# Delta stage: output projection behind the four query projections, gated product behind the second masked copies

## The chip, the cores and the metric

The kernel runs on one core of one Trainium2 chip. The metric is the device time of one execution in microseconds (us). Before the change the median of three runs is 2842.39 us (2831.28 to 2855.82).

## The reference

The program is a two-layer decoder over 64 sequences of 64 tokens with 128 channels: self attention, cross attention and a routed feed-forward in layer 0; a gated delta rule, a stabilised gated attention and a second routed feed-forward in layer 1. The change touches only the gated delta rule. Its core, per token and head, is

```
s = s * alpha[..., None]
pred = jnp.einsum('bhk,bhkv->bhv', kt, s)
s = s + (beta * kt)[..., None] * (vt - pred)[:, :, None, :]
out = jnp.einsum('bhk,bhkv->bhv', qt, s)
```

and what follows it is

```
y = y * jax.lax.rsqrt(jnp.mean(y * y, axis=-1, keepdims=True) + EPS) * head_norm_w
gate = jax.nn.sigmoid(jax.nn.silu(x @ Wu1 + bu1) @ Wu2 + bu2)
y = x + y @ Wo * gate
z = _rms(y, ff_norm_w)
y = y + jax.nn.silu(z @ Wff1) * (z @ Wff3) @ Wff2
```

The product `y @ Wo` is the output projection that is moved, and its product with the gate is the gated product that is moved.

## The kernel before, in words

The 64 sequences are handled as eight groups (0 to 7) of eight sequences, 512 tokens each. Heads go in four pairs (`hp` 0 to 3). Instead of stepping through the tokens, the delta stage builds for every sequence and head a 64x64 triangular system and inverts it in levels: `diag` and `products` (levels 0 to 5) make the entries on TensorE, `masked` copies them out of PSUM under a mask on VectorE (its stage is the products' level plus one), `scale` rescales keys and queries with the decays (VectorE, and GpSimd for its part), and `ax` and `xw` (levels 1 to 5) refine the inverse on TensorE with ScalarE copying results out.

Each engine has its own list of instructions, written out by hand in a loop over `it`, and works through it strictly in order. In round `it` three groups are in flight: the **core** of group `it`, the **front** of group `it+1` (the key, query and decay projections `f_kq`, `f_al` and what follows them), and the **tail** of group `it-1` (`t_ss`, `t_rms`, `o_normed`, the output projection `t_wo`, the gated product `t_gated`, `t_y`, then the feed-forward `t_zz`, `t_ff`, `t_dn`). The change acts in rounds 1 to 7: rounds 1 to 6 have core, front and tail; round 7 has no front, so no projections of a next group. Round 8 is a tail alone.

All front and tail matmuls share PSUM banks 6 and 7. The list `FILLS` (L1999 to L2024) says in which order they take them in turn; `fill` makes TensorE wait until the result two places earlier has been read. So the list must name the fills in the order in which TensorE's program comes to them. Before the change the output projection stands between the fourth key projection and the first query projection. The second query projection therefore takes the bank of the output projection, and waits until `t_gated` on VectorE has read it (`wo_rd`).

The core's products use banks 0 to 3, in two pairs. `pair_free` (L2203) makes the products of head pair `hp` wait for the masked copy two head pairs earlier (`masked`): the products of level 1 for head pair 2 wait for the masked copy of stage 2, head pair 0, and those for head pair 3 wait for that of head pair 1.

Lines to know: `f_kq` L2130, `f_al` L2136, `t_wo` L2175, `products` L2231, `ax` L2246 and L2255, `xw` L2277 on TensorE; `masked` L2695, `scale` L2717 and L2719, `first_inverse` L2725 and L2728, `t_gated` L2757, `t_y` L2764 to L2773, `f_al` L2801 on VectorE; ScalarE's copy of keys and queries L2449.

Of the kernel before, what the change touches and what calls it, by code (L numbers as in the profile page):

```python
# [59 lines left out]
def build(nc, x, ctxT, ctx_tok, small, const, cmask, cmaskT, lmask, sel, norm_sel, w_self, w_cross, w_moe0, w_delta, w_moe1, b2, out,):  # L60
    with ExitStack() as top:
# [1933 lines left out]
        def delta():  # L1995
# [4 lines left out]
            for it in range(-2, NG + 1):  # L2000
                def has(kind, g, *js):
                    if 0 <= g < NG:
                        FILLS.extend((kind, g, j) for j in (js or (0,)))
                has("ss", it - 1, 0, 1, 2, 3)
                has("k", it + 1, 0, 1, 2, 3)
                has("wo", it - 1)
                has("q", it + 1, 0, 1, 2, 3)
                has("al", it + 1, 0, 1, 2, 3)
                has("zz", it - 1)
                has("nrm", it + 1)  # L2010
                if 0 <= it - 1:
                    FILLS.extend((kind, it - 1, n) for n in (0, 1) for kind in ("f1", "f3"))
                has("bk", it + 1, 0, 1, 2, 3)
                if 0 <= it - 1:
                    FILLS.extend((kind, it - 1, n) for n in (2, 3) for kind in ("f1", "f3"))
                has("au", it + 2)
                has("bq", it + 1, 0, 1, 2, 3)
                if 0 <= it + 1 < NG:
                    FILLS.extend([("ct", it + 1, 0), ("bt", it + 1, 0)])
                has("dn", it - 1)  # L2020
                for j in (1, 2, 3):
                    if 0 <= it + 1 < NG:
                        FILLS.extend([("ct", it + 1, j), ("bt", it + 1, j)])
# [7 lines left out]
            def body(ctx, s, block):  # L2031
# [81 lines left out]
                def _(pe):  # L2113
# [13 lines left out]
                    def f_kq(kind, g, *js):  # L2127
                        for j in js:
                            out_ = fill(kind, g, j)
                            pe.matmul(out_[:, :], wD[:, 1 if kind == "k" else 0, j * 128:(j + 1) * 128], h[:, g % 3, :], start=True,  # L2130
                                      stop=True).then_inc(s[kind + "_ps"], 1)

                    def f_al(g, j):
                        out_ = fill("al", g, j)
                        pe.wait_ge(s["au_rd"], g + 1)
                        pe.matmul(out_[:, :], wD[0:64, 4, j * 128:(j + 1) * 128], au[:, :], start=True, stop=True).then_inc(s["al_ps"], 1)  # L2136
# [32 lines left out]
                    def t_wo(g):  # L2169
                        out_ = fill("wo", g)  # L2170
                        pe.wait_ge(s["o_normed"], HDP * (g + 1))
                        for i in range(4):
                            t = slice(i * 128, (i + 1) * 128)
                            for n in range(HDP):
                                last = pe.matmul(out_[:, t], oT[:, n, t], wD[:, 7, n * 128:(n + 1) * 128], start=n == 0,  # L2175
                                                 stop=n == HDP - 1, skip_group_check=True)
                        last.then_inc(s["wo_ps"], 1)
# [136 lines left out]
                    for it in range(-2, NG + 1):  # L2314
                        core, front, tail, ahead = 0 <= it < NG, 0 <= it + 1 < NG, it >= 1, 0 <= it + 2 < NG
# [15 lines left out]
                            products(it, 0, 2, 3)  # L2331
                        if front:
                            f_kq("k", it + 1, 2, 3)
                        if tail:
                            t_wo(it - 1)
                        if core:
                            products(it, 1, 0, 1)
                        if front:
# [2 lines left out]
                            products(it, 1, 2, 3)  # L2341
                        if front:
                            f_kq("q", it + 1, 2, 3)
                            f_al(it + 1, 0)
                            f_al(it + 1, 1)
                        if core:
# [328 lines left out]
                def _(dve):  # L2675
# [75 lines left out]
                    def t_gated(g):  # L2751
                        dve.wait_ge(s["wo_ps"], g + 1)
                        dve.wait_ge(s["gate_in"], 16 * (g + 1))
                        if g >= 1:
                            dve.wait_ge(s["x_y2"], g)
                        yf = y2[:, :, :].rearrange("p i d -> p (i d)")
                        dve.scalar_tensor_tensor(yf, gate[:, :, :].rearrange("p i d -> p (i d)"), 1.0, J[at_fill["wo", g, 0] % 2][:, :],  # L2757
                                                 ALU.add, ALU.mult).then_inc(s["wo_rd"], 1)
# [76 lines left out]
                    for it in range(-1, NG + 1):  # L2835
                        core, front, tail = 0 <= it < NG, 0 <= it + 1 < NG, it >= 1
# [7 lines left out]
                        if core:  # L2844
# [2 lines left out]
                                scale(it, 0, hp)  # L2847
                            for hp in range(HDP):
                                first_inverse(it, hp)
                        if tail:  # L2850
                            t_gated(it - 1)
                        if core:
                            for hp in range(HDP):
                                masked(it, 2, hp)
                                scale(it, 1, hp)
                        if tail:
                            t_y(it - 1)
                        if front:
                            f_al(it + 1, 0)
# [527 lines left out]
```

## Time and profile before

| What | Value |
|---|---|
| median of three runs | 2842.39 us |
| profiled execution | 2843.23 us, its span 2841.4 us |
| TensorE matmul / weight load busy | 2350.2 us (83%) / 1650.9 us (58%) |
| VectorE busy | 1684.7 us (59%) |
| ScalarE / GpSimd busy | 973.5 us (34%) / 728.3 us (26%) |
| mean granted TensorE clock | 0.847 of full speed |
| DMA, mean | 27 GB/s |

The span is the time from the first to the last instruction of the profiled execution. A busy share is an average over all stages; the delta stage lies between about 1062 and 2380 us from the span's start. A round of it takes about 157 us.
### The profile page before, as it was taken

To read this page: it belongs to the slowest core of one execution; us is meant where nothing else is said; L and a number is where in the kernel's file an instruction comes from. 1 tells how busy PE (TensorE), PEld (TensorE's weight loads), DVE (VectorE), ACT (ScalarE), POOL (GpSimd) and SP (SyncE) were. 2 spreads that over 40 slices of the span, in tenths; PEclk is the share of its full clock that TensorE was granted. 3 is DMA by queue.
4 is the path that set the end of the run, shared out by engine and by line. 5 is a ranking of instruction groups with operands and counts; after the bars stand their busy time and mean duration, and the time that the engine had idled before them with its cause. 6 is when DMAs were issued, how large, how long until landed. Compare 5 with 4: busy or idle time off the path is not lost. (4 is left out here: it accounts for less than half of the span.)

```text
span 2841.4 us, 74252 instructions
## 1 busy us (share of the span) xinstructions
PE 2350.2 (83%) x31207; PEld 1650.9 (58%) x31207; DVE 1684.7 (59%) x4470; ACT 973.5 (34%) x1918; POOL 728.3 (26%) x850
## 2 busy tenths in 40 slices
PE   7898998998769568888989898988989787866775
PEld 4666666666657323555656565656656666546553
DVE  4555555555363484868687776768573733368444
ACT  3434334344213252243333334343333341320222
POOL 0110101011017541414231413214141210110774
PEclk9989899989559687989998999999899896555886
DMA  4000000000021240000000000000000002000114
GB/s 153 9 1 9 9 9 5 2 1 1 1 78 52 51 163 16 3 21 6 6 21 2 24 2 21 7 21 6 2 6 2 6 3 90 3 15 17 51 52 118
DMA packets 42507, 75.82 MB, mean 27 GB/s; under 512 B 5988, under 2 KB 27244, under 8 KB 39620
## 3 DMA queue, kind: packets, MB, share of 16 engines
q1 hardware_dynamic: 35140, 56.63, 5.8%
q0 software_dynamic: 7040, 14.43, 1.8%
q8 instruction: 253, 4.15, 0.6%
q14 instruction: 74, 0.61, 0.1%
HBM read 46.73 MB, written 24.31 MB: 25 GB/s over the span
## 5 line engine op out<-in xcount | busy, mean ns | idle before, releaser
L2610 POOL TENSOR_TENSOR delta_scaled_beta_k<-delta_scaled_beta_k,delta_decays 128x256 f32<-128x256 f32 x160 | 124.0, 775 | 425.3 <-DVE weights_sb L2717 244.4
L2695 DVE COPY_PREDICATED delta_neg_a_and_p_t<-delta_level_int,bank 128x256 f32<-128x256 uint8 x384 | 179.3, 538 | 69.3 <-PE bank L2231 68.8
L2255 PEld LDWEIGHTS bank<-delta_inverse,delta_neg_a_and_p_t 64*64 64x64 f32 x5120 | 188.7, 153 | 46.8 <-issue 46.3
L2255 PE MATMUL bank<-delta_inverse,delta_neg_a_and_p_t 64*64 64x64 f32 x5120 | 212.2, 241 | 0.5 <-ACT delta_inverse L2466 0.5
L2460 ACT ACTIVATE delta_two_less_ax<-bank 128x512 f32<-128x512 f32 x160 | 94.8, 597 | 257.6 <-PE bank L2255 257.4
L2231 PE MATMUL bank<-weights_sb,delta_scaled_beta_k 64*64 64x64 f32 x6144 | 128.2, 227 | 46.4 <-DVE delta_neg_a_and_p_t L2695 40.5
L683 POOL TENSOR_TENSOR attn_probs<-attn_probs,attn_row_sum 128x512 f32<-128x512 f32 x64 | 65.3, 1042 | 392.8 <-DVE attn_row_sum L766 392.8
L303 PE MATMUL bank<-attn_z_self_t,weights_sb 128*128 128x256 f32 x512 | 148.9, 442 | 16.4 <-DVE attn_cross_values L741 11.9
L2231 PEld LDWEIGHTS bank<-weights_sb,delta_scaled_beta_k 64*64 64x64 f32 x6144 | 110.1, 139 | 83.7 <-DVE delta_neg_a_and_p_t L2695 58.3
L312 PE MATMUL bank<-attn_w_value_out,attn_z_self_t 128*64 128x512 f32 x512 | 139.7, 670 | 2.1 <-DVE attn_z_value_out L706 1.4
L2277 PE MATMUL bank<-delta_two_less_ax,delta_inverse_t 64*64 64x64 f32 x4096 | 134.0, 218 | 3.3 <-issue 3.2
L750 DVE TENSOR_REDUCE attn_row_max<-bank 128x8 f32<-128x512 f32 x128 | 82.5, 686 | 88.2 <-PE bank L392 58.6
L303 PEld LDWEIGHTS bank<-attn_z_self_t,weights_sb 128*128 128x128 f32 x512 | 105.6, 218 | 45.7 <-issue 21.7
L2277 PEld LDWEIGHTS bank<-delta_two_less_ax,delta_inverse_t 64*64 64x64 f32 x4096 | 127.3, 135 | 4.6 <-issue 3.8
L2466 ACT ACTIVATE delta_inverse<-bank 128x512 f32<-128x512 f32 x128 | 76.4, 597 | 136.6 <-PE bank L2277 136.6
L574 ACT ACTIVATE attn_z_value_out<-bank 128x512 f32<-128x512 f32 x96 | 57.1, 594 | 160.1 <-PE bank L312 160.1
L2626 POOL TENSOR_TENSOR delta_kq_squared<-weights_sb 128x512 f32<-128x512 f32 x64 | 70.8, 1135 | 112.8 <-PE bank L2142 110.2
L2130 PE MATMUL bank<-group_conv_out,weights_sb 128*128 128x512 f32 x128 | 79.0, 735 | 23.3 <-DVE weights_sb L2757 15.7
L2719 DVE TENSOR_TENSOR weights_sb<-weights_sb,delta_decays 128x512 f32<-128x512 f32 x128 | 97.9, 765 | 0.0
L1392 POOL DMA_INDIRECT moe_z_sorted<-z_rows,moe_take_row x71 | 68.7, 968 | 112.6 <-DVE moe_take_row L1684 91.3
L1543 ACT ACTIVATE moe_hidden<-moe_pre_gelu 128x256 f32<-128x256 f32 x71 | 29.6, 416 | 180.1 <-DVE moe_pre_gelu L1705 180.1
L392 PEld LDWEIGHTS bank<-attn_cross_keys,attn_cross_queries 32*128 32x128 f32 x1024 | 73.7, 224 | 28.5 <-issue 28.4
(525 smaller groups left out, 5375.0 us busy)
## 6 DMA issues: line engine op xcount, KB each, us to landing
delta_drives<-front_drive SPq DMA_DIRECT2D x7, 1024.0 KB, 3.9
weights_sb<-in_w_moe_dram SPq DMA_DIRECT2D x1, 4352.0 KB, 15.2
z_rows<-moe_z_all SPq DMA_DIRECT2D x16, 256.0 KB, 2.3
delta_odd_spikes<-delta_drives SPq DMA_DIRECT2D x4, 1024.0 KB, 4.9
weights_sb<-moe_outs SPq DMA_DIRECT2D x8, 512.0 KB, 7.2
weights_sb<-delta_drives SPq DMA_DIRECT2D x3, 1024.0 KB, 5.1
weights_sb<-in_w_delta_dram SPq DMA_DIRECT2D x1, 2816.0 KB, 10.1
weights_sb<-in_ctx_tok_dram SPq DMA_DIRECT2D x8, 264.0 KB, 6.0
```

Of the source, the lines that this page charges most:

```text
L303: last = pe.matmul(out_[:, i * 256:(i + 1) * 256], wA[:, 0 if kind == "q" else 1, m * 128:(m + 1) * 128], zA[:, g % 2, :], start=True, sto ...
L312: last = pe.matmul(out_[64 * hh:64 * hh + 64, :], zA[:, g % 2, 64 * b:64 * b + 64], vo[:, hh, 512 * half:512 * half + 512], start=True, st ...
L750: dve.tensor_reduce(mx[:, o % 2, h, :], ps[h], AX, ALU.max).then_inc(s["max"], 1)
L2130: pe.matmul(out_[:, :], wD[:, 1 if kind == "k" else 0, j * 128:(j + 1) * 128], h[:, g % 3, :], start=True, stop=True).then_inc(s[kind + "_ ...
L2231: last = pe.matmul(two[eo][rows(sg), b4 * 64:b4 * 64 + 64], kr[r, hp, t], second(kq[r, g % 2, :, hp, t], c), start=b < 2, stop=True, skip_ ...
L2255: last = pe.matmul(out_[rows(sg), u], AP[rows(sg), hp, eo, b4, 0, :], X[rows(sg), hp, u], start=False, stop=True, skip_group_check=True)
L2277: last = pe.matmul(out_[rows(sg), u], lhsT, rhs, start=b == 0, stop=True, skip_group_check=True)
L2460: act.activation(W[:, hp, :], bank[4 + hp % 2][:, :], ACT.Copy).then_inc(s["w"], 1)
L2466: act.activation(X[:, hp, :], bank[4 + hp % 2][:, :], ACT.Copy).then_inc(s["x"], 1)
L2610: pool.tensor_tensor(r_[:, :, 0, :], r_[:, :, 0, :], a_[:, :, 1, 0:1].to_broadcast([128, T // (2 * c), c]), ALU.mult)
L2695: last = dve.copy_predicated(second(AP[:, hp, eo, :, :, :].rearrange("p b i n -> p (b i) n"), c), m_, PAIR[hp % 2][eo][:, :].rearrange("p ...
L2719: dve.tensor_tensor(v, v, f.unsqueeze(1).to_broadcast([128, 2, m, c]), ALU.mult).then_inc(s["scaled_kq"], 1)
```

## The change

Three places are edited. On TensorE the output projection of the preceding group goes from between the two level-0 and level-1 product blocks to behind the fourth query projection, ahead of the first two decay projections. `FILLS` follows, so that the banks are taken in the new order: the second query projection now waits for ScalarE's copy of the fourth key projection, and the second decay projection waits for the gated product. On VectorE the gated product goes from ahead of the four masked copies of stage 2 and their scalings to behind them, straight ahead of `t_y`, which needs it. The number of instructions and their sizes stay the same, and no other engine's list changes.

```
@@ FILLS
                 has("ss", it - 1, 0, 1, 2, 3)
                 has("k", it + 1, 0, 1, 2, 3)
+                has("q", it + 1, 0, 1, 2, 3)
                 has("wo", it - 1)
-                has("q", it + 1, 0, 1, 2, 3)
                 has("al", it + 1, 0, 1, 2, 3)
@@ TensorE
                         if front:
                             f_kq("k", it + 1, 2, 3)
-                        if tail:
-                            t_wo(it - 1)
                         if core:
                             products(it, 1, 0, 1)
...
                         if front:
                             f_kq("q", it + 1, 2, 3)
+                        if tail:
+                            t_wo(it - 1)
+                        if front:
                             f_al(it + 1, 0)
                             f_al(it + 1, 1)
@@ VectorE
-                        if tail:
-                            t_gated(it - 1)
                         if core:
                             for hp in range(HDP):
                                 masked(it, 2, hp)
                                 scale(it, 1, hp)
                         if tail:
+                            t_gated(it - 1)
                             t_y(it - 1)
```

TensorE's list in round 1, from the second half of the level-0 products to the start of `ax` of level 1, before:

```order
L2130 MATMUL bank<-group_conv_out,weights_sb 128x512 x2
L2231 MATMUL bank<-weights_sb,delta_scaled_beta_k 64x64 x32
L2130 MATMUL bank<-group_conv_out,weights_sb 128x512 x2
L2175 MATMUL bank<-weights_sb,delta_two_less_ax 128x128 x16
L2231 MATMUL bank<-weights_sb,delta_scaled_beta_k 64x64 x32
L2130 MATMUL bank<-group_conv_out,weights_sb 128x512 x2
L2231 MATMUL bank<-weights_sb,delta_scaled_beta_k 64x64 x32
L2130 MATMUL bank<-group_conv_out,weights_sb 128x512 x2
L2136 MATMUL bank<-delta_alpha_hidden,weights_sb 128x512 x2
L2246 MATMUL bank<-delta_two_eye_bf,ident_bf 128x512
```

and the same place of the changed kernel:

```order
L2130 MATMUL bank<-group_conv_out,weights_sb 128x512 x2
L2231 MATMUL bank<-weights_sb,delta_scaled_beta_k 64x64 x32
L2130 MATMUL bank<-group_conv_out,weights_sb 128x512 x2
L2231 MATMUL bank<-weights_sb,delta_scaled_beta_k 64x64 x32
L2130 MATMUL bank<-group_conv_out,weights_sb 128x512 x2
L2231 MATMUL bank<-weights_sb,delta_scaled_beta_k 64x64 x32
L2130 MATMUL bank<-group_conv_out,weights_sb 128x512 x2
L2175 MATMUL bank<-weights_sb,delta_two_less_ax 128x128 x16
L2136 MATMUL bank<-delta_alpha_hidden,weights_sb 128x512 x2
L2246 MATMUL bank<-delta_two_eye_bf,ident_bf 128x512
```

The output projection (L2175) has gone past two blocks of level-1 products (L2231) and two pairs of query projections (L2130), and now stands two decay projections (L2136) ahead of `ax` (L2246).

VectorE's list in round 1, from the end of the first inverse to the first scalings of level 1, before:

```order
L2725 TENSOR_TENSOR delta4_inverse_t<-delta4_neg_a_and_p_t,delta4_two_eye 128x512
L2728 STREAM_TRANSPOSE delta4_inverse<-delta4_inverse_t 128x512
L2757 SCALAR_TENSOR_TENSOR weights0_sb<-delta4_gate,bank7 128x512
L2695 COPY_PREDICATED delta4_neg_a_and_p_t<-delta4_level64_int,bank0 128x128x2
L2695 COPY_PREDICATED delta4_neg_a_and_p_t<-delta4_level64_int,bank1 128x128x2
L2719 TENSOR_TENSOR weights1_sb<-weights1_sb,delta4_decays 128x2x128x2
```

and in the changed kernel the end of those scalings, where the gated product is now (its lines are numbered one higher there):

```order
L2696 COPY_PREDICATED delta4_neg_a_and_p_t<-delta4_level64_int,bank2 128x128x2
L2696 COPY_PREDICATED delta4_neg_a_and_p_t<-delta4_level64_int,bank3 128x128x2
L2720 TENSOR_TENSOR weights1_sb<-weights1_sb,delta4_decays 128x2x128x2
L2758 SCALAR_TENSOR_TENSOR weights0_sb<-delta4_gate,bank7 128x512
L2765 TENSOR_TENSOR weights0_sb<-weights0_sb 128x512
```

The gated product has gone past eight masked copies and four scalings, and `t_y` follows it at once.

## Rows read from the trace of the kernel before

**Rows 1.** Busy time and clock of the whole delta stage; columns as in its header.

```profile
core 0: us, PE busy (x) PEld busy (x) DVE busy (x) ACT busy (x) POOL busy (x), PEclk, DMA share, GB/s
1062.00:2380.00 1318.00, 1142.28 (x21265) 755.02 (x21264) 876.77 (x2062) 476.96 (x803) 359.25 (x445) 0.91 0.04 13
```

**Rows 2.** TensorE in order of time, round 2; columns in the first row.

```profile
start us, us, engine line op out<-in xcount [idle before <-releaser]
1444.32 3.73 PE L2175 MATMUL bank<-weights_sb,delta_two_less_ax 128*128 128x128 f32 x32
1447.99 1.16 PE L2231 MATMUL bank<-weights_sb,delta_scaled_beta_k 64*64 64x64 f32 x64
1449.08 1.12 PE L2130 MATMUL bank<-group_conv_out,weights_sb 128*128 128x512 f32 x2
1452.05 1.12 PE L2130 MATMUL bank<-group_conv_out,weights_sb 128*128 128x512 f32 x2 [1.85 <-DVE weights_sb L2757]
1453.26 0.70 PE L2231 MATMUL bank<-weights_sb,delta_scaled_beta_k 64*64 64x64 f32 x32
1455.00 0.70 PE L2231 MATMUL bank<-weights_sb,delta_scaled_beta_k 64*64 64x64 f32 x32 [1.04 <-DVE delta_neg_a_and_p_t L2695]
1455.63 1.98 PE L2130 MATMUL bank<-group_conv_out,weights_sb 128*128 128x512 f32 x4
1457.55 1.98 PE L2136 MATMUL bank<-delta_alpha_hidden,weights_sb 64*128 64x512 f32 x4
1459.46 0.39 PE L2246 MATMUL bank<-delta_two_eye_bf,ident_bf 128*128 128x512 bf16 x1
1459.78 1.15 PE L2255 MATMUL bank<-delta_inverse,delta_neg_a_and_p_t 64*64 64x64 f32 x32
...
1464.86 0.27 PE L2231 MATMUL bank<-weights_sb,delta_scaled_beta_k 64*64 64x64 f32 x2
```

**Rows 3.** VectorE in order of time, round 2, same columns.

```profile
1451.35 0.65 DVE L2757 SCALAR_TENSOR_TENSOR weights_sb<-delta_gate,bank 128x512 f32<-128x512 f32 x1
1451.92 1.28 DVE L2695 COPY_PREDICATED delta_neg_a_and_p_t<-delta_level_int,bank 128x256 f32<-128x256 uint8 x2
...
1459.35 0.68 DVE L2764 TENSOR_TENSOR weights_sb<-weights_sb 128x512 f32<-128x512 f32 x1
...
1465.67 0.43 DVE L2695 COPY_PREDICATED delta_neg_a_and_p_t<-delta_level_int,bank 128x256 f32<-128x256 uint8 x1 [1.79 <-PE bank L2231]
```

**Rows 4.** Every output projection of the trace (L2175), entries on TensorE, times in ns.

```profile
engine op xcount: duration ns min/median/max, first and last start us, forms
L2175 PE MATMUL bank<-weights_sb,delta_two_less_ax x256: 273/275/580, 1287.1 to 2346.2; 128*128 128x128 f32 x128
```

**Rows 5.** Who waited for the gated product (L2757): us in all, times.

```profile
  PE bank L2130: 15.7, 6
```

**Rows 6.** Both engines in order of time, round 5, the same place.

```profile
1924.96 0.65 DVE L2757 SCALAR_TENSOR_TENSOR weights_sb<-delta_gate,bank 128x512 f32<-128x512 f32 x1
1925.67 2.07 PE L2130 MATMUL bank<-group_conv_out,weights_sb 128*128 128x512 f32 x2 [3.38 <-DVE weights_sb L2757]
1935.00 1.15 PE L2255 MATMUL bank<-delta_inverse,delta_neg_a_and_p_t 64*64 64x64 f32 x32
```

**Rows 7.** TensorE in order of time, round 7 (no front), the same place.

```profile
2231.51 5.89 PE L2175 MATMUL bank<-weights_sb,delta_two_less_ax 128*128 128x128 f32 x32
...
2242.64 1.13 PE L2231 MATMUL bank<-weights_sb,delta_scaled_beta_k 64*64 64x64 f32 x32 [4.15 <-DVE delta_neg_a_and_p_t L2695]
2244.39 1.14 PE L2231 MATMUL bank<-weights_sb,delta_scaled_beta_k 64*64 64x64 f32 x32 [0.61 <-DVE delta_neg_a_and_p_t L2695]
...
2252.58 0.27 PE L2231 MATMUL bank<-weights_sb,delta_scaled_beta_k 64*64 64x64 f32 x2
```

**Rows 8.** Busy time and clock of three stretches of 8 us, rounds 5 and 7.

```profile
1925.00:1933.00 8.00, 7.33 (x71) 3.80 (x72) 8.00 (x15) 1.32 (x3) 4.87 (x8) 0.57 0.00 1
2228.00:2236.00 8.00, 6.49 (x85) 6.19 (x86) 8.00 (x13) 0.00 (x0) 4.60 (x7) 0.57 0.00 0
2242.00:2250.00 8.00, 6.75 (x131) 5.38 (x131) 7.96 (x16) 0.60 (x1) 4.73 (x7) 0.57 0.01 2
```

More of the change, by code:

```diff
@@ L2005, in delta @@
                 has("k", it + 1, 0, 1, 2, 3)
+                has("q", it + 1, 0, 1, 2, 3)
                 has("wo", it - 1)
-                has("q", it + 1, 0, 1, 2, 3)
                 has("al", it + 1, 0, 1, 2, 3)
@@ L2333, in _ @@
                             f_kq("k", it + 1, 2, 3)
-                        if tail:
-                            t_wo(it - 1)
                         if core:
@@ L2343, in _ @@
                             f_kq("q", it + 1, 2, 3)
+                        if tail:
+                            t_wo(it - 1)
+                        if front:
                             f_al(it + 1, 0)
@@ L2849, in _ @@
                                 first_inverse(it, hp)
-                        if tail:
-                            t_gated(it - 1)
                         if core:
@@ L2856, in _ @@
                         if tail:
+                            t_gated(it - 1)
                             t_y(it - 1)
```

## The prediction

> **What bounds the kernel now.** I first read the busy times of the stage that the change touches [rows 1]. TensorE has matmuls running in 1142.3 of 1318 us (87%), VectorE 876.8 us (67%); ScalarE and GpSimd have half of that or less. So TensorE is the likely bound, but a share says nothing of one place. The next view is TensorE's list in order of time around the moved work, in round 2 [rows 2], and VectorE's beside it [rows 3].
>
> The reader is to see two stretches there. From 1444 to 1455 us TensorE has time to spare: it stands still for 1.85 us until the gated product has read its bank and for 1.04 us until a masked copy has been made. Between those it does what it has, and VectorE sets the pace. From 1455.00 us on it is the other way round: TensorE goes from the second block of level-1 products through two query projections, two decay projections and `ax` to the products of level 2 at 1464.86 us without a gap, and VectorE stands still for 1.79 us before its next masked copy, until those products are there. The output projection starts at 1444.32 us, in the stretch with time to spare. The change puts it behind 1455 us, in the stretch without.
>
> **The parts of the change, in round 2.** I move each step in the clock of the trace.
>
> *The gated product leaves the head of VectorE's stretch.* The first masked copy starts when the gated product did, at 1451.35 instead of 1451.92 us: 0.57 us earlier [rows 3]. The third block of level-1 products waits for that copy, so it starts at 1453.26 - 0.57 = 1452.69 us, the fourth at 1454.43 and the third query projection at 1455.06 us [rows 2]. Gain: 0.57 us on the path.
>
> *The wait for the bank goes.* TensorE waited for the gated product in six rounds, 15.7 us in all [rows 5]. I give nothing for it. Right behind the query projection that waited stand the products that need the masked copy, and VectorE makes that copy only after its first inverse, which this change does not touch. What is late next is that masked copy, on the same engine.
>
> *The output projection.* It has 32 entries, and from its start to the next instruction's are 1447.99 - 1444.32 = 3.67 us at the upper clock level [rows 2]. The two query projections ahead of it take 1457.55 - 1455.63 = 1.92 us and end at 1456.98, the projection at 1460.65, the two decay projections (1459.46 - 1457.55 = 1.91 us) at 1462.56 us. There `ax` starts, at 1459.46 us before: **+3.10 us**, which is 3.67 less 0.57.
>
> *What covered it is gone.* In its old place the projection cost nothing: the time that it leaves there turns into idle time. With it gone the level-1 products start at 1444.32 us, the first two query projections end near 1444.32 + 1.09 + 1.98 = 1447.4 us, and TensorE then stands still until 1452.69 us, for 5.3 us in one piece, where it stood still for 1.85 and 0.1 us.
>
> *The wait that is added.* VectorE's gated product now comes after the last scaling, at 1459.35 - 0.57 = 1458.8 us, and waits there until 1460.65 us. Behind it are `t_y`, two readings of decay projections, and the masked copies of stage 3. Before, VectorE went from `t_y` at 1459.35 to the end of those readings at 1465.67 - 1.79 = 1463.88 us, 4.53 us. With the gated product (0.57) that gives 1460.65 + 0.57 + 4.53 = 1465.8 us, and the products for which it waits next come 3.10 us later than before, at about 1465.67 + 3.10 = 1468.8 us. So there are 3 us to spare and this wait costs nothing. The second decay projection needs the gated product too: it is read by 1461.3 us, and the first decay projection ends at about 1461.6 us. Covered, by 0.3 us; if not, some tenths each. Everything later in the round is behind `ax` and those masked copies on all four engines, none has work in hand there, and so I let the whole 3.10 us go through to the round's end. No DMA is issued or moved; the transfer of the gate starts some us later and is needed a round on.
>
> *The clock.* What does TensorE run at after standing still for 5 us? Round 7 shows it: it stood still for 4.15 us ahead of 2242.64 us, and the 8 us around have a granted clock of 0.57 [rows 7, 8], which is (1 - 0.57) x 2 x 8 = 6.9 us at the lower level (1.2 GHz) and the rest at the upper (2.4 GHz). The products at 2242.64 us were slow already (1.13 us for a block that takes 0.70 in round 2 [rows 2]), so the low level spanned the 1.75 us from there to the fourth block at 2244.39, and then 6.9 - 1.75 = 5.1 us of unbroken work. The page "TensorE: Matmul & The Clock Gate" of the Trainium skill, Part 1, says that the throttled state is the default and activity releases it; by that rule, which speaks against this change, an idle stretch costs something even where nothing waits in it, and this trace agrees.
> In rounds 1 to 6 the changed kernel has the same pattern with a longer rest: still for 5.3 us, a block of products, a short wait, then unbroken work with the output projection in it. At half speed 5.1 us of work lose 2.55 us; call it **2.6 us** a round. From below: round 5 already has such a stretch after standing still for 3.38 us; from its gated product to `ax` it needs 1935.00 - 1924.96 = 10.04 us [rows 6] where round 2 needs 1459.78 - 1451.35 = 8.43 [rows 2, 3], so 1.6 us; and nothing, if the clock stays up. From above: all 6.9 us in unbroken work lose 3.4 us. I take 2.6, the row with the same pattern. The output projection alone shows the size: 5.89 us in round 7 against 3.73 in round 2 [rows 7, 2], entries of up to 580 ns against a median of 275 [rows 4].
> The same page, under "Back-to-back issue gap", has about 81 ns for each matmul with 128 columns in a stream; by that, as an estimate, the projection's 32 entries would be 2.6 us, the step 2.0 us a round and the whole sum 7 us less. The row measures 3.67 us and it is taken.
>
> *Round 7.* Without a front the projection follows the fourth block of products, which now starts at 2244.39 - 0.57 = 2243.8 and ends near 2244.9 us. The projection takes the slow 5.8 us there and ends at 2250.7; `ax` then runs at the upper level in 1464.86 - 1459.46 = 5.4 us [rows 2], so the level-2 products start at 2256.1 instead of 2252.58 us [rows 7]: **+3.5 us**. Round 8 has no core, and its order does not change.
>
> **The sum.** Rounds 1 to 6: 6 x (3.1 + 2.6) = 34.2 us. From this goes what rounds 4 to 6 lose to the low level already: 1.6 us in round 5, about 0.2 in each of the other two, 2.0 in all. Round 7: 3.5. Together 35.7 us. On the profiled execution (2843.23 us) that is 2878.9; the median of the runs is 0.8 us lower, so I forecast **2878 us**, 1.25% more.
>
> **Rivals.**
> - *The path without the clock.* The slow stretches fall elsewhere, or where nobody waits: 6 x 3.1 + 3.5 - 2.0 = 20 us, 2863 us, 0.7% more. For it: rounds 1 to 3 stood still for 1.85 us in that place and kept the upper level. Against it: both rests of rows 6 and 7, of 3.38 and 4.15 us, were followed by the lower one. Chance 0.20.
> - *The bank wait was the bound: faster.* One mechanism, at the second query projection: if what TensorE does after the wait for the gated product were late because of that wait, taking it away would give back up to its 15.7 us, and the moved projection would have to fit in VectorE's 7.5 us of copies and scalings. That gives 2842 - 16 = 2826 us at most. It decides if TensorE is not continuously busy from 1455 us to 1464.86 us. The 1.04 us wait for a masked copy right after, and VectorE's own wait of 1.79 us, speak against it. Chance 0.05.
> - *A later stretch takes it back.* The delay goes through `ax`, but some engine further on (VectorE with its spike potentials, for one) was the bound there and gives the delay back: +0 to 12 us, 2843 to 2855 us. For it: VectorE is busy 67% of the stage and must be the bound in places. Against it: VectorE itself starts late after 1465 us. Chance 0.10.
> - *Worse.* The rest in one round moves the slow level into `ax` too, or the second decay projection waits as well: another 2 us a round, 2890 us. Chance 0.05.
> - The forecast: 0.60.
>
> Runs of this kernel differ by up to 0.9%; in a median about 1% either way is what can be told from no change. The bounds for the clock alone (0 to 3.4 us a round) give 2863 to 2884 us; with the third rival's upper end and half of the runs' spread (12 us) on the far side the range is **2853 to 2892 us**. Faster by over 1% (below 2814 us): only part of the second rival, 0.02. Slower by over 1% (above 2871 us): the forecast nearly whole, the worse case, and a little of the first rival, 0.66. Within 1%: 0.32.
>
> **What the changed profile would show.** TensorE has no idle time before a query projection (L2130) put down to the gated product, but some 5 us in one piece before the third block of level-1 products, put down to a masked copy. The output projection stands behind the fourth query projection and its entries have a higher median than 275 ns. The gated product has idle time of 2 to 5 us before it on VectorE, put down to the output projection. From the last first-inverse transpose to `ax` it takes about 14 us instead of 8.4, the stage's mean clock is below 0.91, and a round takes 5 to 6 us more. The forecast is wrong if a round grows by less than 2 us, or if TensorE is at the upper level through the output projection.

## The result

The changed kernel takes 2877.51 us in the median of ten runs (2869.5 to 2886.67), the kernel before 2848.06 us in the median of ten runs beside them (2831.28 to 2855.82). The ratio is 1.0113, with a 95% interval of 1.009 to 1.0137: slower by 26 to 39 us. (The quotient of the two medians, 1.0103, is not the same estimate; it lies in the interval.) The forecast was 2878 us, slower by 1.25%. The profiled executions have spans of 2841.4 us before and 2875.2 us after, 33.8 us apart.

The profile after, the whole delta stage; the columns are those of [rows 1]. The window is 40 us longer, to hold the later end of the stage; the mean clock is the same 0.91:

```profile
1062.00:2420.00 1358.00, 1149.15 (x21283) 762.92 (x21283) 876.18 (x2077) 474.30 (x802) 356.19 (x444) 0.91 0.04 14
```

TensorE in order of time in round 2 of the changed kernel, the stretch that [rows 2] show of before (start, us, engine, line, what it does, idle time before it and what ended it):

```profile
1446.31 1.98 PE L2130 MATMUL bank<-group_conv_out,weights_sb 128*128 128x512 f32 x4
1453.86 1.13 PE L2231 MATMUL bank<-weights_sb,delta_scaled_beta_k 64*64 64x64 f32 x32 [5.57 <-DVE delta_neg_a_and_p_t L2696]
1455.61 1.13 PE L2231 MATMUL bank<-weights_sb,delta_scaled_beta_k 64*64 64x64 f32 x32 [0.62 <-DVE delta_neg_a_and_p_t L2696]
1456.67 3.61 PE L2130 MATMUL bank<-group_conv_out,weights_sb 128*128 128x512 f32 x4
1460.11 3.73 PE L2175 MATMUL bank<-weights_sb,delta_two_less_ax 128*128 128x128 f32 x32
1463.78 1.98 PE L2136 MATMUL bank<-delta_alpha_hidden,weights_sb 64*128 64x512 f32 x4
1465.69 0.39 PE L2246 MATMUL bank<-delta_two_eye_bf,ident_bf 128*128 128x512 bf16 x1
```

and VectorE beside it, from the last transpose of the first inverse on, the stretch of [rows 3]:

```profile
1451.92 0.71 DVE L2729 STREAM_TRANSPOSE delta_inverse<-delta_inverse_t 128x512 f32<-128x512 f32 x1
1452.55 1.26 DVE L2696 COPY_PREDICATED delta_neg_a_and_p_t<-delta_level_int,bank 128x256 f32<-128x256 uint8 x2
...
1463.88 0.69 DVE L2758 SCALAR_TENSOR_TENSOR weights_sb<-delta_gate,bank 128x512 f32<-128x512 f32 x1 [3.84 <-PE bank L2175]
...
1471.91 0.77 DVE L2696 COPY_PREDICATED delta_neg_a_and_p_t<-delta_level_int,bank 128x256 f32<-128x256 uint8 x2 [3.56 <-PE bank L2231]
```

The bank wait of the second query projection is gone, and one rest of 5.57 us stands in its place. It ends with the first masked copy, which has moved ahead by the length of the gated product. From the fourth block of products at 1455.61 us TensorE has no rest until the products of level 2, and the output projection lies in that unbroken work. VectorE now has idle time at both ends: 3.84 us until the output projection is done, and 3.56 us instead of 1.79 [rows 3] until the products of level 2 are there.

To follow this over all rounds I use one distance: from the end of the last first-inverse transpose on VectorE (here 1451.92 + 0.71 = 1452.63 us) to the start of `ax` on TensorE (here 1465.69, so 13.06 us). I call it the distance to `ax`. In [rows 2, 3] it is 8.04 us, counted from 1451.42 us.

| Distance to ax, us | round 1 | 2 | 3 | 4 | 5 | 6 | mean |
|---|---|---|---|---|---|---|---|
| before | 8.03 | 8.04 | 8.04 | 8.22 | 9.64 | 8.19 | 8.36 |
| after | 12.97 | 13.06 | 13.29 | 13.01 | 12.72 | 13.00 | 13.01 |

That is 27.9 us more over the six rounds. In round 7 the distance to the products of level 2 behind `ax` goes from 11.76 to 14.52 us, 2.8 us more. Together 30.7 of the span's 33.8 us. From the last transpose of round 1 to that of round 7 the time grows from 946.6 to 979.7 us, 33.1 us; 5.2 us of these lie behind `ax`, in stretches whose order does not change. Up to the last transpose of round 1 the changed kernel is 5.2 us early (1288.99 against 1294.19 us). Stretches whose order is the same differ as much between other runs: the last transpose of round 1 is done at 1288.99 us here and at 1302.54 us in after_quarter below. I give these differences no cause.

### The profile page after: what moved, and what is told of

It reads as the page before. It is cut to its first block and busy times, and to the rows that moved or that the text cites. A ratio compares the mean times of both kernels' runs of the same rounds, so it can differ in the third digit from the quotient of the medians.

```text
span 2875.2 us, 74252 instructions
## 1 busy us (share of the span) xinstructions
PE 2342.4 (81%) x31207; PEld 1642.5 (57%) x31207; DVE 1682.3 (59%) x4470; ACT 974.8 (34%) x1918; POOL 728.9 (25%) x850
## 5 line engine op out<-in xcount | busy, mean ns | idle before, releaser
L2231 PE MATMUL bank<-weights_sb,delta_scaled_beta_k 64*64 64x64 f32 x6144 | 134.2, 233 | 90.3 <-DVE delta_neg_a_and_p_t L2696 86.1
L2231 PEld LDWEIGHTS bank<-weights_sb,delta_scaled_beta_k 64*64 64x64 f32 x6144 | 114.5, 144 | 131.9 <-DVE delta_neg_a_and_p_t L2696 109.2
L2612 POOL TENSOR_TENSOR delta_decays<-delta_decays 128x256 f32<-128x256 f32 (+4 forms) x160 | 89.9, 562 | 0.0
```

The lines of the kernel that those rows point to most:

```text
L2231: last = pe.matmul(two[eo][rows(sg), b4 * 64:b4 * 64 + 64], kr[r, hp, t], second(kq[r, g % 2, :, hp, t], c), start=b < 2, stop=True, skip_ ...
L2612: pool.tensor_tensor(a_[:, :, 0, 0:1], a_[:, :, 0, 0:1], a_[:, :, 1, 0:1], ALU.mult).then_inc(s["scaled_kr"], 1)
```

## The experiments

In all of them the ratio is to the kernel before, run on the same chip, with its 95% interval.

**before_quarter: what does the output projection cost in its old place?**

```
-                            for n in range(HDP):
+                            for n in range(1):
                                 last = pe.matmul(out_[:, t], oT[:, n, t], wD[:, 7, ...], start=n == 0,
-                                                 stop=n == HDP - 1, skip_group_check=True)
+                                                 stop=True, skip_group_check=True)
```

> The kernel before, with only the first of the four head pairs in the output projection: 4 matmuls (8 entries) of 16 a round, about 2.75 us of TensorE less in the old place, in seven rounds (part of the computation left out). Theory (that place has time to spare): nothing is saved; TensorE rests about 1.85 + 2.75 = 4.6 us before the second query projection, and may then run slowly as it does in the changed kernel, so 0 to +12 us against the kernel before (ratio 1.000 to 1.004). Rival (the projection costs its own time wherever it stands): 7 x 2.75 = 19 us less, ratio 0.993.

Measured: 2843.71 us against 2843.71 us, ratio 0.9993 (0.9968 to 1.0017). Nothing is saved, and the rival's 0.993 is outside the interval. The cut also acts in round 8, a tail alone, so the kernel leaves out a little more than the expectation counted. Round 2 of its trace shows where the time goes:

```profile
1450.75 2.08 PE L2130 MATMUL bank<-group_conv_out,weights_sb 128*128 128x512 f32 x2 [4.54 <-DVE weights_sb L2757]
1452.76 2.09 PE L2231 MATMUL bank<-weights_sb,delta_scaled_beta_k 64*64 64x64 f32 x64
```

The rest of 1.85 us in [rows 2] is 4.54 us here, and what follows it runs at the lower clock level: the query projection takes 2.08 us for 1.12. The distance to `ax` is 8.89 us in the mean, 0.5 us longer than with the whole projection.

**after_quarter: and in the new place?** The same edit in the changed kernel.

> The changed kernel with the same cut: only the first head pair in the output projection (part of the computation left out). Theory (in the new place every us of it is on the path): 7 x 2.75 = 19 us less than the changed kernel, so a ratio to the kernel before of about 1.0113 - 0.0068 = 1.0045, and ax of level 1 starts about 2.75 us sooner after the last first-inverse transpose (10.2 us instead of 13.0). What the low clock level costs stays, since the rest before it stays. Rival (the loss is the clock or something later, not the projection): ratio stays at 1.010 to 1.012.

Measured: 2850.52 us against 2843.71 us, ratio 1.0018 (0.9993 to 1.0042), where the changed kernel has 1.0113 (1.009 to 1.0137). The distance to `ax` is 10.41 us in the mean against 13.01, so 2.6 us a round for the cut; 2.75 were expected. In round 7 the level-2 products come 11.83 us after the last transpose instead of 14.52. These places add up to 18 us, close to the 19 expected. The two ratios are 27 us apart; from their intervals I estimate some 10 us either way for that, so 18 is not excluded, though the expected 1.0045 lies just above the interval of this run. One cut of one size saves nothing in one place and nearly its whole length in the other.

```profile
1466.39 3.78 PE L2130 MATMUL bank<-group_conv_out,weights_sb 128*128 128x512 f32 x4
1469.96 1.14 PE L2175 MATMUL bank<-weights_sb,delta_two_less_ax 128*128 128x128 f32 x8
1471.03 1.98 PE L2136 MATMUL bank<-delta_alpha_hidden,weights_sb 64*128 64x512 f32 x4
```

The projection takes 1.07 us to the next instruction's start instead of 3.67, and the query projections ahead of it are slow as in the changed kernel (3.78 us for four entries, 1.98 in [rows 2]).

**after_filler: is the clock part of the loss?**

```
                             f_kq("q", it + 1, 0, 1)
+                        if tail and core:
+                            for _n in range(16):
+                                pe.matmul(bank[4][:, :], identb[:, :], eye2b[...], start=True, stop=True, ...)
```

> The changed kernel with 16 spare bf16 matmuls of 512 columns (about 3.5 us at the upper clock level) in the idle stretch between the second and the third block of query and level-1 work; their output is overwritten, nothing waits for them. Theory (path plus clock): the clock stays up, the 1.9 us a round that the low level costs in rounds 1 to 6 go, and 3.1 us a round stay: 11 to 13 us less than the changed kernel, ratio to the kernel before about 1.007; ax starts 11.1 us after the last transpose instead of 13.0, and the window around the moved projection has a granted clock of 1.00. Rival (the clock is no part of it): ratio stays at 1.011, ax at 13.0. If the level has already fallen when the fillers run, they take up to 6.9 us and delay the products by up to 1.6 us in that round.

Measured: 2871.48 us against 2843.71 us, ratio 1.0083 (1.0058 to 1.0107). The clock part is there, but the fillers keep the clock up in one round only. The distance to `ax` is 11.10 us in round 3 and 12.5 to 12.7 us in the others. The clock of 6 us, in round 2 from the third block of products on, in round 3 from 1.6 us ahead of that block:

```profile
1453.00:1459.00 6.00, 4.95 (x70) 2.88 (x71) 6.00 (x10) 0.60 (x1) 3.67 (x6) 0.72 0.02 4
1614.00:1620.00 6.00, 3.37 (x70) 2.03 (x71) 6.00 (x11) 0.62 (x2) 3.96 (x7) 1.00 0.00 0
```

The granted clock is 0.72 in the one and 1.00 in the other. In round 2 the rest that was left was only 1.63 us long, with a second one of 1.04 us behind a block of 0.70 us. So my expectation failed on one point: filling the long rest in part did not keep the clock up. The length of what is left does not decide it either: in round 3, where the clock stayed up, the rests were 2.12 and 1.05 us, and in round 1, where it fell, 2.13 and 1.04 us.

**after_filled: both rests filled.** The diff is against after_filler.

```
-                            for _n in range(16):
+                            for _n in range(22):
...
-                            products(it, 1, 2, 3)
+                            products(it, 1, 2)
+                        if tail and core:
+                            for _n in range(4):
+                                pe.matmul(bank[4][:, :], identb[:, :], eye2b[...], start=True, stop=True, ...)
+                        if core:
+                            products(it, 1, 3)
```

> The changed kernel with both rests filled: 22 spare bf16 matmuls (about 4.8 us at the upper level) ahead of the third block of level-1 products and 4 (0.9 us) between the third and the fourth. With 16 in the first rest alone the clock stayed up in one round of six (ax 11.1 us after the last transpose) and fell in five (12.5 to 12.7). Theory (the low level follows from how little TensorE does in the whole stretch up to the fourth block, so the 1 us rest counts too): the clock stays up in all or nearly all rounds, ax at 11.1 to 11.4 us, the level-1 stretch at a granted clock of 1.00; 1.9 us a round less than the changed kernel in six rounds, ratio to the kernel before 1.007. Rival (the clock falls there for another reason, for instance a fixed moment of the round): ax stays at 12.5 to 13.0 us, ratio 1.010.

Measured: 2864.23 us against 2844.09 us, ratio 1.0083 (1.0059 to 1.0107). The distance to `ax` is 11.10 or 11.11 us in each of rounds 1 to 6, and the granted clock of round 2's whole stretch is 1.00:

```profile
1448.61 4.91 PE L2340 MATMUL bank<-delta_two_eye_bf,ident_bf 128*128 128x512 bf16 x22
1454.36 0.71 PE L2231 MATMUL bank<-weights_sb,delta_scaled_beta_k 64*64 64x64 f32 x32 [0.84 <-DVE delta_neg_a_and_p_t L2706]
1455.00 1.04 PE L2346 MATMUL bank<-delta_two_eye_bf,ident_bf 128*128 128x512 bf16 x4
1456.10 0.70 PE L2231 MATMUL bank<-weights_sb,delta_scaled_beta_k 64*64 64x64 f32 x32
...
1464.22 0.39 PE L2246 MATMUL bank<-delta_two_eye_bf,ident_bf 128*128 128x512 bf16 x1
```

```profile
1446.00:1464.00 18.00, 16.94 (x166) 9.73 (x166) 15.91 (x25) 2.39 (x4) 12.58 (x16) 1.00 0.01 1
```

This splits the loss. With the clock up, 11.11 - 8.04 = 3.07 us a round are left: that is the path. The other 13.01 - 11.11 = 1.90 us are the clock. Six times both, less the 1.9 us that rounds 4 to 6 had lost to the clock before the change (table), gives the 27.9 us. In the time of whole runs the clock part is not resolved: 1.0083 and the changed kernel's 1.0113 have intervals that overlap. It rests on the trace.

**own_bank: was the bank wait ever the bound?** The projection stays where it was.

```
-                has("wo", it - 1)
...
-                        out_ = fill("wo", g)
+                        out_ = bank[4]
...
+                                    pe.wait_ge(s["wo_rd"], g)
```

The last added line stands in `ax` of level 1. The gated product reads bank 4 and goes behind the masked copies, as in the change.

> The output projection stays in its old place but writes bank 4, which no work uses there, so that the second query projection no longer waits for the gated product; the gated product goes behind the four masked copies as in the change, and ax of level 1 waits for it. So the bank wait (15.7 us in all in the kernel before) is gone and nothing else is moved on TensorE. Theory (that wait was never the bound): only the 0.57 us of the gated product are gained, 7 x 0.57 = 4 us at most, partly lost again where the rest lets the clock fall (ax at 7.5 us after the last transpose with the clock up, about 9 with it down): ratio 0.997 to 1.001. Rival (the bank wait was the bound): 12 to 16 us less, ratio 0.994 to 0.996.

Measured: 2862.7 us against 2844.09 us, ratio 1.0078 (1.0054 to 1.0103). Both expectations missed, the rival's by far: the wait is gone and nothing comes back. Round 2, where [rows 2] have the wait of 1.85 us, and then round 7:

```profile
1452.67 1.98 PE L2129 MATMUL bank<-group_conv_out,weights_sb 128*128 128x512 f32 x4
1456.18 0.70 PE L2230 MATMUL bank<-weights_sb,delta_scaled_beta_k 64*64 64x64 f32 x32 [1.53 <-DVE delta_neg_a_and_p_t L2695]
1457.92 0.95 PE L2230 MATMUL bank<-weights_sb,delta_scaled_beta_k 64*64 64x64 f32 x32 [1.05 <-DVE delta_neg_a_and_p_t L2695]
1458.81 3.35 PE L2129 MATMUL bank<-group_conv_out,weights_sb 128*128 128x512 f32 x4
...
2257.99 0.58 PE L2246 MATMUL bank<-delta_two_eye_bf,ident_bf 128*128 128x512 bf16 x1 [4.01 <-DVE weights_sb L2757]
```

The second query projection no longer waits, and TensorE rests for 1.53 us ahead of the next products instead: the wait has moved by one instruction. The products start 1.24 us after the last transpose, in [rows 2, 3] 1.84 us: 0.60 us are gained, which is what the gated product leaves at the head. Behind these products the clock falls (3.35 us for four entries), in all six rounds; the distance to `ax` is 9.27 us in the mean against 8.36. Round 7 has a cost that I had not thought of: there `ax` waits 4.01 us for the gated product, which this kernel puts behind the masked copies, and the products of level 2 come 15.95 us after the last transpose instead of 11.76. So the two places account for 5.5 + 4.2 = 9.7 us of the 22 us that the ratio stands for. The spans of the two profiled executions are 14.5 us apart (2855.9 and 2841.4), and what the rest is stays open.

**middle and middle_head: a third place.** The output projection behind query projections 0 and 1, so inside the rest; the gated product behind the second masked copy and its scaling (middle) or back at the head of the four (middle_head).

```
                             f_kq("q", it + 1, 0, 1)
+                        if tail:
+                            t_wo(it - 1)
                         if core:
                             products(it, 1, 2, 3)
```

> A third place: the output projection behind the first two query projections, that is in the idle stretch itself, ahead of the third block of level-1 products; the gated product behind the second of the four masked copies of stage 2. Theory: TensorE's 3.7 us are covered again, and the 0.57 us that the gated product took from the head of VectorE's stretch are gained in seven rounds, 4 us, with up to 2 us from the clock in rounds 4 to 6: 2 to 6 us less than the kernel before, ratio 0.998 to 1.000; ax starts about 7.5 us after the last transpose. Rival (any place behind the query projections costs): ratio over 1.005. Rival (the bank wait of the second query projection was the bound): 15 us less, ratio 0.995.

> The third place for the output projection, but the gated product back at the head of VectorE's stretch, ahead of the masked copies of stage 2. It separates the 0.57 us from the rest. Theory: against the third place with the gated product behind two masked copies, the third block of level-1 products starts 0.57 us later after the last transpose (1.84 us instead of 1.27), and ax at 8.0 us with the clock up or 9.5 with it down. Rival (the gated product costs nothing at the head): the third block starts at 1.27 us as well.

Measured for middle: 2849.58 us against 2843.71 us, ratio 1.0001 (0.9976 to 1.0026). So a place behind the first two query projections need not cost, if it is ahead of the third block of products. The distance to `ax` is the expected 7.45 us in round 6 alone and 8.9 to 9.1 us in the other five, where the clock falls; the 1.5 us lost there outweigh the 0.57 us gained. middle_head had one run (2852.12 us) and serves for its trace. The third block of level-1 products in round 2, first in middle (last transpose ended at 1449.76 us), then in middle_head (1454.40 us), there with the two query projections and the output projection ahead of it:

```profile
1451.00 0.70 PE L2232 MATMUL bank<-weights_sb,delta_scaled_beta_k 64*64 64x64 f32 x32 [1.49 <-DVE delta_neg_a_and_p_t L2696]
```

```profile
1448.07 1.98 PE L2131 MATMUL bank<-group_conv_out,weights_sb 128*128 128x512 f32 x4
1449.89 3.83 PE L2176 MATMUL bank<-weights_sb,delta_two_less_ax 128*128 128x128 f32 x32
1456.23 0.70 PE L2232 MATMUL bank<-weights_sb,delta_scaled_beta_k 64*64 64x64 f32 x32 [2.51 <-DVE delta_neg_a_and_p_t L2696]
```

1.24 and 1.83 us after the transpose: the gated product at the head costs 0.59 us there, which is the 0.57 us of the prediction. middle_head also takes the bank wait away without moving the gated product: its first two query projections run without a stop, and still the third block comes 1.83 us after the transpose, against 1.84 us in [rows 2, 3]. Its distance to `ax`, expected at 8.0 us or at 9.5 with the clock down, is 9.4 to 9.7 us in four rounds, but 10.8 and 10.9 us in rounds 4 and 5, where the decay projections run slowly too (2.51 us for 1.98 in round 4).

**middle_filled: the third place with the clock kept up.** 6 spare matmuls ahead of the third block, 4 ahead of the fourth.

> The third place (output projection behind the first two query projections, gated product behind the second masked copy of stage 2) with its two rests filled: 6 spare bf16 matmuls (1.3 us) ahead of the third block of level-1 products, 4 (0.9 us) ahead of the fourth. Unfilled, ax came 7.5 us after the last transpose in one round and 8.9 to 9.1 in five. Theory: the clock stays up, ax at 7.5 us in all rounds, against 8.36 on average before, and 2.8 us less in round 7: 6 x 0.86 + 2.8 = 8 us less than the kernel before, ratio 0.997. Rival (the fillers delay what stands behind them, or the clock falls all the same): ratio 1.000 or more, ax at 8.5 us or later.

Measured: 2837.0 us against 2844.09 us, ratio 0.9986 (0.9966 to 1.0005). The distance to `ax` is 7.44 or 7.45 us in all six rounds, as expected, and that to the level-2 products in round 7 is 9.02 us. The gain that the ratio gives, 4 us, is half of the 8 us expected and not clear of none.

**spread: useful work in both rests.** In middle, query projection 2 goes ahead of the output projection and query projection 3 between the third and the fourth block of products; the gated product stands ahead of the second copy's scaling.

```
-                            f_kq("q", it + 1, 0, 1)
+                            f_kq("q", it + 1, 0, 1, 2)
                         if tail:
                             t_wo(it - 1)
                         if core:
-                            products(it, 1, 2, 3)
+                            products(it, 1, 2)
                         if front:
-                            f_kq("q", it + 1, 2, 3)
+                            f_kq("q", it + 1, 3)
+                        if core:
+                            products(it, 1, 3)
```

> Useful work instead of spare matmuls in both rests: TensorE's order is level-1 products 0 and 1, query projections 0 to 2, output projection, level-1 products 2, query projection 3, level-1 products 3, decay projections 0 and 1, ax; the gated product stands behind the second masked copy of stage 2, ahead of its scaling. Theory (from the fourth block of products on every us on TensorE is on the path, ahead of the third it is free): two query projections (1.9 us) leave the path, so ax comes 7.45 - 1.9 = 5.6 us after the last transpose with the clock up, against 8.36 before. VectorE then becomes the bound at the masked copies of stage 3: it is ready 12.0 us after the transpose, against 14.2 us before, so 2.2 us a round are kept in six rounds and 2.8 in round 7: 12 to 16 us less than the kernel before, ratio 0.994 to 0.996. Rival (VectorE sets the pace up to ax as well, through the masked copies of stage 2): ax not before 7 us, ratio 0.998 or more.

Measured: 2831.95 us against 2846.91 us, ratio 0.9942 (0.9917 to 0.9968), 15 us faster than the kernel before and, by the two ratios, 1.7% faster than the changed one. TensorE and VectorE in round 2 (last transpose ended at 1446.97 us):

```profile
1443.85 3.73 PE L2176 MATMUL bank<-weights_sb,delta_two_less_ax 128*128 128x128 f32 x32
1448.21 0.70 PE L2232 MATMUL bank<-weights_sb,delta_scaled_beta_k 64*64 64x64 f32 x32 [0.62 <-DVE delta_neg_a_and_p_t L2699]
1448.84 1.12 PE L2131 MATMUL bank<-group_conv_out,weights_sb 128*128 128x512 f32 x2
1449.95 0.70 PE L2232 MATMUL bank<-weights_sb,delta_scaled_beta_k 64*64 64x64 f32 x32
1450.58 1.98 PE L2137 MATMUL bank<-delta_alpha_hidden,weights_sb 64*128 64x512 f32 x4
1452.49 0.39 PE L2247 MATMUL bank<-delta_two_eye_bf,ident_bf 128*128 128x512 bf16 x1
```

```profile
1457.87 1.41 DVE L2805 SCALAR_TENSOR_TENSOR delta_decays<-delta_odd_spikes,small_sb,bank 128x512 f32<-128x512 f32 x2
1459.19 0.76 DVE L2699 COPY_PREDICATED delta_neg_a_and_p_t<-delta_level_int,bank 128x256 f32<-128x256 uint8 x2
```

One rest of 0.62 us is left in this round (up to 1.05 us in the others), the clock stays up, and the distance to `ax` is 5.52 or 5.53 us in all six rounds (5.6 expected). VectorE has no idle time ahead of the masked copy of stage 3 any more, where it had 1.79 us [rows 3]; it starts that copy 12.22 us after the transpose, against 1465.67 - 1451.42 = 14.25 us before. From here on VectorE is the bound in this stretch.

## Why the prediction was right, and where it was not

**What bounds the stretch: right.** The two quarter kernels show it without a trace: cutting the projection costs or saves nothing ahead of 1455 us (0.9993) and saves about 1% behind it (1.0113 to 1.0018).

**The gated product, 0.57 us: right.** The third block of products starts 1.23 us after the transpose in the changed kernel, 1.24 in middle, 1.83 us with the gated product at the head.

**The bank wait, worth nothing: right.** middle_head takes it away with the gated product still at the head, and the third block of products starts 1.83 us after the transpose, before 1.84. own_bank takes it away with the output projection in its old place, but moves the gated product too; it is slower, and its third block gains only the 0.60 us of the gated product.

**The output projection, 3.10 us: right.** With the clock held up it is 3.07 us (after_filled). The second decay projection did not delay TensorE, and the wait of VectorE cost nothing: 3.84 us idle, and then 3.56 us to spare where 3 were forecast.

**The clock, 2.6 us a round: right in kind, too large.** This is the term of the sum that was mis-sized. It is 1.90 us (after_filled against the changed kernel), within the bounds of 0 and 3.4. The prediction took round 7's pattern, 5.1 us of unbroken slow work. In round 2 the slow work goes from the fourth products at 1455.61 to about 1460 us, 4.4 us, and the output projection behind it runs at the upper level, 3.73 us as before. The reason is when the level falls. In round 7 of before it fell as the third block started (granted clock 1.00 up to 2242.6 us, 0.83 from 2242 to 2243). Here it fell in the rest, some 0.7 us ahead of that block, so that part of the slow stretch met no work:

```profile
1452.00:1453.00 1.00, 0.00 (x0) 0.00 (x0) 1.00 (x2) 0.00 (x0) 1.00 (x2) 1.00 0.00 0
1453.00:1454.00 1.00, 0.14 (x4) 0.14 (x8) 1.00 (x3) 0.00 (x0) 0.78 (x1) 0.57 0.00 0
1459.00:1460.00 1.00, 1.00 (x2) 0.30 (x1) 1.00 (x2) 0.38 (x1) 0.50 (x2) 0.51 0.00 0
1460.00:1461.00 1.00, 1.00 (x9) 0.89 (x8) 0.04 (x1) 0.60 (x1) 0.82 (x2) 1.00 0.00 0
```

Slow work also lost less than the half that was counted: the fourth block and the two query projections take 4.50 us to the output projection's start, against 2.55 us in [rows 2] to the decay projections' start. That is 1.95 us for 4.4 us at the lower level. By the same windows of 1 us the level falls between 0.3 us (round 3) and 1.4 us (round 5) ahead of the third block, and these are the rounds with the longest and the shortest distance to `ax`, 13.29 and 12.72 us.

The output projection itself has a row in the trace, its entries' duration in the changed kernel (minimum, median and maximum in ns), to be held against [rows 4]:

```profile
L2175 PE MATMUL bank<-weights_sb,delta_two_less_ax x256: 273/275/580, 1296.4 to 2379.1; 128*128 128x128 f32 x128
```

The median is the same 275 ns. The prediction named a higher median and a lower mean clock of the stage as signs of its clock step, and named a projection at the upper level as a sign against the forecast. All three signs failed: in rounds 1 to 6 the slow level falls on the products and on the third and fourth query projections, and the output projection takes 3.73 to 3.81 us. The sign was tied to the wrong instructions, while the loss was there.

**What the slow clock comes from: incomplete.** The prediction spoke of one long rest. after_filler left rests of 1.6 to 2.1 and 1.04 us and the clock fell in five rounds of six; middle, with rests of 1.5 to 1.9 and 1.04 us, lost it in five of six; own_bank, with 1.5 and 1.05 us in three of its rounds, in all of these. after_filled and middle_filled, with both rests filled, kept it up in every round. So rests far shorter than the one of the prediction can be followed by the lower level here. Which of the two rests matters is not shown: after_filled has more spare matmuls than after_filler in the first rest too, 22 for 16.

**Round 7, 3.5 us: 2.8 measured.** The same term once more: the projection takes 5.09 us to the next start there (an entry of 5.25 us), not the slow 5.8.

```profile
2271.70 1.13 PE L2231 MATMUL bank<-weights_sb,delta_scaled_beta_k 64*64 64x64 f32 x32 [0.61 <-DVE delta_neg_a_and_p_t L2696]
2272.76 5.25 PE L2175 MATMUL bank<-weights_sb,delta_two_less_ax 128*128 128x128 f32 x32
2277.85 0.38 PE L2246 MATMUL bank<-delta_two_eye_bf,ident_bf 128*128 128x512 bf16 x1
```

**The rivals.** No later stretch takes the delay back: from round 1 to round 7 the time between the last transposes grows by 33.1 us, more than the distances to `ax` alone. The rival without the clock is refuted by the 1.90 us a round.

**The sum.** 30.7 us in the places that it speaks of, against 35.7 forecast; the medians of ten runs are 29.5 us apart (26 to 39 us by the interval). That the forecast time of 2878 us is so near 2877.51 us is partly luck: the kernel before had a median of 2848.06 us in the ten runs, not the 2842.39 us from which the forecast was counted. The start was 5.7 us too low and the step between the medians 6.2 us too large (35.7 against 29.5), and the two nearly cancel.

**The rule on the clock.** The page "TensorE: Matmul & The Clock Gate" of the Trainium skill, Part 1, says that activity releases the throttle. after_filled agrees: matmuls whose result nobody reads, put into the rests, take 1.9 us off each round. By its section "Back-to-back issue gap" the step would, as an estimate, have been 2.0 us a round with the projection at 2.6; the trace has 3.07 and 3.67, and the measurement decides.

## What to carry to other kernels

Before moving work, ask of the old place who waits behind it: here the projection stood in front of a wait for another engine and cost nothing, and the wait that it seemed to cause (1.85 us) was followed at once by the wait that really counted. Work moved past the last wait of a stretch is paid in full, and the rest that it leaves behind may cost again through the clock. Going the other way pays: work from the stretch with no waits, put into the rests ahead of it, gave 0.6%.

## What the runs showed of the hardware

- Rests that cost nothing in waiting did cost through the clock: with the same work and order, 13.01 us from the transpose to `ax` with rests of about 5.6 and 0.6 us, and 11.11 us with spare matmuls in them; 8.9 to 9.1 against 7.44 us in the third place.
- Whether the clock falls does not follow from the length of the rests alone. The kernel before, with rests of 1.85, 0.1 and 1.04 us, kept it up in this stretch in rounds 1 to 3; own_bank, with one wait less and rests of 1.53 and 1.05 us in rounds 2, 3 and 5 (3.2 and 0.6 us in the others), lost it in all six. In middle, rounds 3 and 6 have the same order and the same rests of 1.91 and 1.04 us: the distance to `ax` is 9.08 us in the one and 7.45 us in the other. What decides between such rounds stays open.
